# A Perceiver layer on one core: the token stage without a register loop, fc2 and b2 stacked along the contraction, the first norm's statistics earlier

### What does this kernel compute?

```python
x = x + relu(softmax(ln(x) @ (ctx @ W.T + b).T) @ ctx @ W.T + b)    # per batch, 512 context rows
q, k = rope(ln(x) @ Wq.T), rope(ln(x) @ Wk.T)                       # rounded to bf16
o = exp(causal(q @ k.T / sqrt(512))).sum(-1)                        # one number a token
x = x + relu(o @ fc1_w.T + fc1_b) @ fc2_w.T + fc2_b                 # fc1: 1 -> 16, fc2: 16 -> 512
e = argmax(ln(x) @ Wg + bg)                                         # 16 experts, at most 128 tokens each
x = x + gate * (relu(buf[e] @ W1[e] + b1[e]) @ W2[e] + b2[e])       # 512 -> 2048 -> 512
```

### Which lines change?

- The token stage has no register loop: all 18 steps are written out.
- fc2 and its operand are split into three bf16 parts each. The 16 rows of fc2 stand several times along the contraction of 128, in the parts that GROUP_PART gives, beside the parts of the hidden tile, and the bias takes three rows. One bf16 matmul takes the place of one float32 matmul. VectorE splits fc2 once, and the hidden tile in every step with four dependent operations (`split_inner`).
- fc2's matmul stands behind the first quarter of the next tile's attention product, no longer ahead of the transposes.
- b2's high and low half stand along the contraction, so one matmul takes the place of two for each expert.
- The statistics of the first norm come ahead of the maximum of the scores on VectorE, and its Newton steps ahead of the third norm's on GpSimd.
- The tables of fc1 and fc2 come padded from DRAM, in place of being zeroed and partly loaded.

```diff
+GROUP_PART = np.array([0, 1, 2, -1, 0, 1, 0, -1])
...
-        b2_split = carve(D).bitcast(F16).rearrange("p (s n) -> p s n", s=2)
+        b2_split = carve(D // 2).bitcast(F16)
...
         def each_step(eng, step):
-            for i in range(-1, 4):
-                step(i, i // 2, i % 2, True, True, i >= 0, i >= 1, i >= 2)
-            with eng.Fori(2, TILES // 2 - 1) as k:
-                for p in range(2):
-                    step(2 * k + p, k, p, True, True, True, True, True)
-            for i in range(TILES - 2, TILES + 2):
-                step(i, i // 2, i % 2, False, i < TILES - 1, i < TILES, i <= TILES, True)
+            for i in range(-1, TILES + 2):
+                step(i, i // 2, i % 2, i < TILES - 2, i < TILES - 1, 0 <= i < TILES, 1 <= i <= TILES, i >= 2)
...
-                sp.wait_ge(zeroed, 3)
-                sp.dma_start(fc1_rows[:, 0:INNER], fc1_w.partition_broadcast(P)).then_inc(padded, 16)
-                sp.dma_start(fc1_bias[0:INNER, :], fc1_b).then_inc(padded, 16)
-                sp.dma_start(fc2[0:INNER, :], fc2_t).then_inc(padded, 16)
-                sp.dma_start(fc2[32:33, :], fc2_b).then_inc(padded, 16)
+                sp.dma_start(fc1_rows[:], fc1_w.partition_broadcast(P)).then_inc(padded, 16)
+                sp.dma_start(fc1_bias[:], fc1_b).then_inc(padded, 16)
+                sp.dma_start(fc2[:], fc2_rows).then_inc(padded, 16)
...
-            sp.dma_start(b2_raw[0:E, :], b2).then_inc(b2_in, 16)
+            for at in (0, 32):
+                sp.dma_start(b2_raw[at:at + E, :], b2).then_inc(b2_in, 16)
...
-                if back2:
-                    pe.wait_ge(inner_done, i - 1)
+
+                def fc2_step():
+
+                    pe.wait_ge(inner_split, 4 * (i - 1))
                     pe.wait_ge(pre_done, min(i, TILES) if straight else i)
-                    pe.matmul(of_ps[:, :], inner[:], fc2[:], start=True, stop=True).then_inc(fc2_done, 1)
+                    if straight and i == 2:
+                        pe.wait_ge(fc2_split, 8)
+                    pe.matmul(of_ps[:, :], inner_parts[:], fc2_parts[:], start=True, stop=True).then_inc(fc2_done, 1)
                     rest(2)
+
+                if back2 and not cur:
+                    fc2_step()
...
+                        if back2 and c == 0:
+                            fc2_step()
...
-                            pe.matmul(y_ps[:, :], sel, b2_split[:, 0], start=True, stop=False)
-                            pe.matmul(y_ps[:, :], sel, b2_split[:, 1], start=False, stop=False)
+                            pe.matmul(y_ps[:, :], sel, b2_split, start=True, stop=False)
...
+                    after(act, inner_split, 4 * (i - 2))
                     act.activation(inner[:], small_ps[:, H1:H1 + P], ACT.Relu, bias=fc1_bias[:]).then_inc(inner_done, 1)
...
-            dve.memset(fc1_rows[:], 0.0).then_inc(zeroed, 1)
-            dve.memset(fc1_bias[:], 0.0).then_inc(zeroed, 1)
-            dve.memset(fc2[:], 0.0).then_inc(zeroed, 1)
...
+            def split_inner(t):
+
+                at = 4 * t
+                dve.wait_ge(inner_done, t + 1)
+                after(dve, fc2_done, t)
+                dve.tensor_copy(inner_parts[:], inner[:]).then_inc(inner_split, 1)
+                alone(dve, inner_split, at + 1)
+                dve.tensor_tensor(masked[64:P, :], inner[64:P, :], inner_parts[64:P, :], ALU.subtract
+                                  ).then_inc(inner_split, 1)
+                alone(dve, inner_split, at + 2)
+                dve.tensor_copy(inner_parts[64:P, :], masked[64:P, :]).then_inc(inner_split, 1)
+                alone(dve, inner_split, at + 3)
+                dve.tensor_tensor(inner_parts[96:P, :], masked[96:P, :], inner_parts[96:P, :], ALU.subtract
+                                  ).then_inc(inner_split, 1)
+
+            def split_fc2():
+
+                rest = x1[:, 1]
+                mid, low = (row[:, 0, n * (D // 2):(n + 1) * (D // 2)].bitcast(BF16) for n in range(2))
+                dve.wait_ge(padded, 16 * 3)
+                dve.tensor_copy(fc2_parts[:], fc2[:]).then_inc(fc2_split, 1)
+                dve.wait_ge(fc2_split, 1)
+                dve.tensor_tensor(rest, fc2[:], fc2_parts[:], ALU.subtract).then_inc(fc2_split, 1)
+                dve.wait_ge(fc2_split, 2)
+                dve.tensor_copy(mid, rest).then_inc(fc2_split, 1)
+                dve.wait_ge(fc2_split, 3)
+                dve.tensor_tensor(low, rest, mid, ALU.subtract).then_inc(fc2_split, 1)
+                dve.tensor_scalar(fc2_parts[:], fc2_parts[:], is_high, None, ALU.mult).then_inc(fc2_split, 1)
+                dve.wait_ge(fc2_split, 5)
+                dve.scalar_tensor_tensor(out=fc2_parts[:], in0=mid, scalar=is_mid, in1=fc2_parts[:], op0=ALU.mult,
+                                         op1=ALU.add).then_inc(fc2_split, 1)
+                dve.wait_ge(fc2_split, 6)
+                dve.scalar_tensor_tensor(out=fc2_parts[:], in0=low, scalar=is_low, in1=fc2_parts[:], op0=ALU.mult,
+                                         op1=ALU.add).then_inc(fc2_split, 2)
...
+                if ahead2 and not starting:
+                    stats_ahead()
                 if cur:
...
+                    split_inner(i - 2)
...
+                    split_fc2()
                 if straight and i >= TILES:
 
                     chunk_low(0, SPLIT[0] if i == TILES else SPLIT[2])
-                if ahead2 and not starting:
-                    stats_ahead()
...
+                if ahead2 and not (isinstance(i, int) and i == -1):
+                    rstd(0, i + 2, mv[:, 0])
                 if back2 and not (isinstance(i, int) and i == TILES + 1):
                     rstd(2, i - 2, row[:, p, D:D + 2])
-                if ahead2 and not (isinstance(i, int) and i == -1):
-                    rstd(0, i + 2, mv[:, 0])
...
+    p = np.arange(P)
+    fold = np.where(p < 64, p % 32, -1)
+    columns = np.stack([p, fold, GROUP_PART[p // INNER] == 0, GROUP_PART[p // INNER] == 1, GROUP_PART[p // INNER] == 2], 1)
+    columns[48:51, 2:] = np.eye(3)
+    f32 = np.concatenate([np.eye(P, dtype=np.float32), mask, desc, columns.astype(np.float32)], 1)
...
+    used = GROUP_PART >= 0
+    fc1_w = np.where(np.repeat(used, INNER), np.tile(a("L0_attn_fc1_w").reshape(INNER), P // INNER), 0)
+    fc1_b = np.where(np.repeat(used, INNER), np.tile(a("L0_attn_fc1_b").reshape(INNER), P // INNER), 0)
+    fc1_b[48:51] = 1
+    fc2_rows = np.where(np.repeat(used, INNER)[:, None], np.tile(a("L0_attn_fc2_w").T, (P // INNER, 1)), 0)
+    fc2_rows[48:51] = a("L0_attn_fc2_b")
```

More of the change, by code:

```diff
@@ L52, with program @@
 RESTS = ((9, 2, 0, 0, 5, 6, 0), (4, 2, 18, 11, 5, 38, 7))
+GROUP_PART = np.array([0, 1, 2, -1, 0, 1, 0, -1])
 PB, H1 = 0, 128
 RT, PX = 0, 16
-def program(nc, x, ctx, ctx_tr, w_nat, w_t, wq_t, wk_t, b_row, b_col, fc1_w, fc1_b, fc2_t, fc2_b, wg, bg,
+def program(nc, x, ctx, ctx_tr, w_nat, w_t, wq_t, wk_t, b_row, b_col, fc1_w, fc1_b, fc2_rows, wg, bg,
             w1, b1, w2, b2, consts, consts16, out):
@@ L124, in program @@
         x3_t = sb("x3_transposed", [P, 2, C, P], F16)
-        cst = sb("tables_f32", [P, 2 * P + E + 1], F32)
+        cst = sb("tables_f32", [P, 2 * P + E + 5], F32)
         ident, mask = cst[:, 0:P], cst[:, P:2 * P]
-        desc, p_index = cst[:, 2 * P:2 * P + E], cst[:, 2 * P + E:2 * P + E + 1]
+        desc = cst[:, 2 * P:2 * P + E]
+        p_index, p_fold, is_high, is_mid, is_low = (cst[:, 2 * P + E + n:2 * P + E + n + 1] for n in range(5))
         cst16 = sb("tables_bf16", [P, 2 * D + 2 * P], BF16)
@@ L136, in program @@
         fc1_bias = sb("fc1_bias", [P, 1], F32)
-        fc2 = sb("fc2", [P, D], F32)
+        fc2 = sb("fc2_raw", [P, D], F32)
+        fc2_parts = sb("fc2_parts", [P, D], BF16)
+        inner_parts = sb("inner_parts", [P, P], BF16)
         wg_raw = sb("wg_raw", [P, C, E], F32)
@@ L208, in program @@
         small_lo = sem("small_lo")
-        zeroed = sem("zeroed")
+        fc2_split = sem("fc2_split_steps")
         padded = sem("padded")
@@ L258, in program @@
         inner_done = sem("inner_done")
+        inner_split = sem("inner_split_steps")
         fc2_done = sem("fc2_done")
@@ L596, in step @@
                     if straight and i == 2:
-                        pe.wait_ge(padded, 16 * 4)
+                        pe.wait_ge(padded, 16 * 3)
                     pe.matmul(small_ps[:, H1:H1 + P], fc1_rows[:], exp_t[:], start=True, stop=True).then_inc(h1_done, 1)
@@ L766, in step @@
                     act.wait_ge(h1_done, i - 1)
-                    after(act, fc2_done, i - 2)
-                    if straight and i == 2:
-                        act.wait_ge(zeroed, 4)
+                    after(act, inner_split, 4 * (i - 2))
                     act.activation(inner[:], small_ps[:, H1:H1 + P], ACT.Relu, bias=fc1_bias[:]).then_inc(inner_done, 1)
@@ L866, in _ @@
             rows_hi(0)
-            act.wait_ge(b2_in, 16)
```

(24 more changed lines are left out.)

### Where does the old version spend its time?

The page is one execution under the profiler, slowest core; times in us unless marked ns, Lnnn a source line. Parts: engine busy times, 40 slices in busy tenths (PEclk is TensorE's granted clock), DMA queues, the critical chain, the costliest instruction groups (busy, mean ns, idle before and its releaser), DMA issues.

```text
span 823.6 us, 20494 instructions
## 1 busy us (share of the span) xinstructions
PE 788.4 (96%) x7831; PEld 519.6 (63%) x7831; DVE 539.9 (66%) x1161; ACT 396.0 (48%) x647; POOL 142.6 (17%) x380
## 2 busy tenths in 40 slices
PE   5899999999999999999889999999999999999995
PEld 3456666666665666565437767667777766677763
DVE  2265666665566656656776777757788777777880
ACT  2343333333333333334426666656666766766670
POOL 2211123333222223311220000001101010011110
PEclk9999999999999999999999999999999999999999
DMA  9999665566555655555259999949999999999930
GB/s 349 386 352 378 251 252 212 203 235 247 217 211 193 242 218 191 228 216 235 72 193 337 375 384 384 366 169 365 349 379 374 369 389 360 389 350 366 388 131 13
DMA packets 46661, 232.99 MB, mean 283 GB/s; under 512 B 9030, under 2 KB 9158, under 8 KB 22035
## 3 DMA queue, kind: packets, MB, share of 16 engines
q1 hardware_dynamic: 42770, 223.36, 72.0%
q0 software_dynamic: 3840, 8.93, 2.8%
HBM read 219.12 MB, written 16.84 MB: 286 GB/s over the span
## 4 chain that ended last, share of the span: by engine, by line
PE 76%; POOL 7%; DVE 6%; issue 5%; ACT 2%; DMA 2%; POOLq 1%; DVEq 0%; SPq 0%; ACTq 0%
PE out_fc_ps L710 13%; PE scores_ps L539 7%; PE out_fc_ps L509 5%; PE out_fc_ps L511 5%; PE out_fc_ps L510 5%; PE q_routing_ps L509 4%; PE q_routing_ps L511 4%; PE q_routing_ps L510 4%; PE k_self_scores_ps L511 4%; PE k_self_scores_ps L510 4%; PE k_self_scores_ps L509 4%; PE u_att_ps L622 3%; PE out_fc_ps L607 2%; PE transposes_a_ps L518 2%; PE u_att_ps L509 2%
## 5 line engine op out<-in xcount | busy, mean ns | idle before, releaser
L880 DVE SCALAR_TENSOR_TENSOR ions_then_split_chunks<-raw_weights,ions_then_split_chunks 128x2048 f16<-128x2048 f32 x64 | 145.4, 2285 | 57.7 <-ACT ions_then_split_chunks L837 57.3
L837 ACT ACTIVATE ions_then_split_chunks<-raw_weights 128x2048 f16<-128x2048 f32 x64 | 120.3, 1934 | 0.0
L509 PE MATMUL q_routing_ps<-ctions_then_expert_tiles,ions_then_split_chunks 128*128 128x128 f16 x512 | 87.8, 220 | 0.0
L510 PE MATMUL q_routing_ps<-ctions_then_expert_tiles,ions_then_split_chunks 128*128 128x128 f16 x512 | 87.7, 219 | 0.0
L511 PE MATMUL q_routing_ps<-ctions_then_expert_tiles,ions_then_split_chunks 128*128 128x128 f16 x512 | 87.7, 219 | 0.0
L880 DVE SCALAR_TENSOR_TENSOR text_then_split_chunks<-ntext_then_raw_weights,text_then_split_chunks 128x2048 f16<-128x2048 f32 x32 | 72.8, 2288 | 7.1 <-ACT text_then_split_chunks L837 7.1
L1191 POOL DMA_INDIRECT out<-ctions_then_expert_tiles x16 | 27.9, 1746 | 280.4 <-DVE ctions_then_expert_tiles L1123 165.6
L856 ACT ACTIVATE ctions_then_expert_tiles<-q_routing_ps,ctions_then_expert_tiles 128x128 f32<-128x128 f32 x128 | 37.4, 398 | 76.2 <-PE q_routing_ps L511 76.2
L856 ACT ACTIVATE ctions_then_expert_tiles<-k_self_scores_ps,ctions_then_expert_tiles 128x128 f32<-128x128 f32 x128 | 36.9, 382 | 56.2 <-PE k_self_scores_ps L511 56.2
L837 ACT ACTIVATE text_then_split_chunks<-ntext_then_raw_weights 128x2048 f16<-128x2048 f32 x32 | 61.3, 1935 | 0.0
L710 PE MATMUL out_fc_ps<-ntext_then_raw_weights,ctions_then_expert_tiles 128*128 128x512 f32 x128 | 56.3, 592 | 0.0
(11 more groups left out here) (208 smaller groups left out, 2174.3 us busy)
## 6 DMA issues: line engine op xcount, KB each, us to landing
raw_weights<-w SPq DMA_DIRECT2D x64, 1024.0 KB, 7.1
ntext_then_raw_weights<-w SPq DMA_DIRECT2D x48, 1024.0 KB, 7.0
ntext_then_raw_weights<-ctx_tr SPq DMA_DIRECT2D x16, 1024.0 KB, 6.7
ntext_then_raw_weights<-ctx SPq DMA_DIRECT2D x16, 1024.0 KB, 6.8
text_then_split_chunks<-ctx_tr SPq DMA_DIRECT2D x16, 1024.0 KB, 6.7
text_then_split_chunks<-ctx SPq DMA_DIRECT2D x16, 1024.0 KB, 6.8
text_then_split_chunks<-w SPq DMA_DIRECT2D x16, 1024.0 KB, 10.0
slot_table<-rows_for_slots SPq DMA_DIRECT2D x16, 258.0 KB, 10.8
```

The source lines that it names most:

```text
L509: pe.matmul(out_ps, left[0], right[0], start=first, stop=False)
L510: pe.matmul(out_ps, left[0], right[1], start=False, stop=False)
L837: act.activation(w_split[kk][:, 0], raw[kk], ACT.Copy, scale=WS).then_inc(w_hi[kk], 1)
L880: dve.scalar_tensor_tensor(out=dst, in0=src, scalar=scale, in1=high, op0=ALU.mult, op1=ALU.subtract).then_inc(done, 1)
```

### How fast was the old version?

| | |
|---|---|
| time, median of 3 runs | 825.41 us (825.31 to 825.5) |
| the profiled execution's own time | 825.31 us |
| its span in the trace | 823.6 us |
| TensorE (PE) busy | 788.4 us, 96% of the span |
| VectorE (DVE) busy | 539.9 us, 66% |
| ScalarE (ACT) busy | 396.0 us, 48% |
| GpSimd (POOL) busy | 142.6 us, 17% |
| PE's share of the chain that ended last | 76% |
| mean granted TensorE clock | 0.993 of full speed |

### Faster or slower?

About level: a run takes 0.45% more time than it did.

| | before | after |
|---|---|---|
| time, median | 825.31 us (824.67 to 825.5, 5 runs) | 829.27 us (827.2 to 830.24, 5 runs) |
| ratio to before, 95% interval | | 1.0045 (1.003 to 1.0061) |
| the profiled execution's own time, and its span | 825.31, 823.6 us | 828.24, 826.5 us |
| TensorE busy | 788.4 us | 776.3 us |
| VectorE busy | 539.9 us | 555.9 us |

The kernel became slower by 0.45%. TensorE's recorded busy time is 12 us shorter (fc2's 16 matmul records are missing from this trace, so a part of that is not real), and the program takes 4 us longer.

What follows compares the result with a forecast made beforehand. TensorE was taken to set the pace. Gains of 5.5 (fc2), 2 (first norm) and 3.5 (b2), less 1.5 (third norm) and 1.5 (tables, split, drain), gave 8 us: 817.4 us, range 811 to 823.5, 8 times in 10.

Steps and rivals of the forecast that it cites:

- the statistics' move forward: Token stage: statistics ahead of the scores' maximum push the normalised tile back by some 0.1 us a tile.
- All costs at start and end: Larger fc tables, their split on VectorE and the drain: a cost of about 1.5 us together.
- the way to end slower: About 829 us if late rows, VectorE ahead of the softmax's maximum and TensorE waits for the third norm coincide; slower 0.08.
- its first condition: In the first tiles the rows for the next norm land late and VectorE stands in front of the softmax's maximum.
- its second: The third norm's later start makes TensorE wait over 0.6 us in each tile.
- The hidden tile's split: Token stage: four dependent steps and the later fc2 delay the third norm, about 0.1 us a tile, 1.5 us.
- The loop: Token stage: removing the register loop gains about 0, since TensorE is already busy for 98.96 of 100 us.
- The first norm's move in steady steps: Token stage: moving the first norm forward removes the 0.19 us wait before the transposes, about 2 us in all.
- fc2 was priced at 0.37 us a tile: Token stage: transposes start 0.69 us earlier, less 0.10 and 0.22; 0.37 us a tile, 5.5 us over 15 tiles.
- b2 was priced at 3.5 us: Expert stage: one b2 matmul goes for each of 16 experts, 16 x 0.22 = 3.5 us.

### Why was the prediction wrong?

Forecast were 817.4 us, with 811 to 823.5 as the range, and a gain; measured were 829.27 us and a loss of 0.45%.

**The main cause: VectorE waits at the start for rows that come late.** The change puts the statistics of the first norm, which need the rows of the tile two steps ahead, in front of the maximum of the current scores. In steady steps these rows are there. In step 0, where the transfers are full (DMA busy for 1.01 of the stretch from 20 to 45 us, 379 GB/s), they were issued at 19.7 us and landed only when VectorE had stood 7.98 us for them, at 31.5 us; for the last 5.8 us of that the scores were ready. The maximum of tile 0 came at 32.3 instead of 25.9 us. While it waited, TensorE idled 4.9 us before its next matmuls, and its clock fell from 2.4 to 1.2 GHz (mean 0.52 of full speed from 31.7 to 41.9 us, 1.00 before). So the attention product of tile 0 took 6.31 us for 16 records where it had taken 3.65. Tile 1 was 9.4 us late. With the statistics forward alone, all else as before, the kernel took 830.88 us. With them put back in step 0 alone the clock stayed full, but the same wait (7.91 us) came in step 1, tile 1 was as late, and the time was 828.45 us. With them put back in steps 0 to 2, all else as changed, tile 1 was on time and the kernel took 820.06 us, 9.2 us below the changed kernel (8.3 us when each is held against the runs of before beside it). The Trainium skill, "Perfetto Trace Analysis", section "Tensor Engine Instruction (MATMUL, LD_WEIGHTS)", says that VectorE, ScalarE and GpSimd work strictly in order; the trace agrees, since the maximum started 0.1 us after the last operation of the statistics did, though the last matmul of the scores had ended at 25.75 us (before the change it started at 25.9 us). The Trainium skill's "TensorE: Matmul & The Clock Gate", section "Back-to-back issue gap", gives a cold matmul (at the lower clock) about twice the step of a warm one; the trace agrees, since the 6.31 against 3.65 us are a factor of 1.73 at a mean granted clock of 0.57 over these matmuls, and 1 / 0.57 is 1.75.

**The step that failed.** The prediction priced the statistics' move forward by a steady step, at 0.1 us a tile, and put VectorE's wait for the rows in the first steps at nothing in its sum. All costs at start and end (larger tables, the split of fc2, the drain) stood at 1.5 us together. Measured were 9.4 us at the start, through that wait, and 5.3 us in the drain. The trace of before had the price: there VectorE got these rows at 30.93 us, 5 us behind the maximum of tile 0 at 25.90, so a maximum that stands behind the statistics comes 5.9 us later (an estimate from these rows, with 0.9 us for the statistics themselves). The prediction had named the late rows only as the way to end slower, at 829 us. That way came true in its first condition; its second, a wait for the third norm of over 0.6 us in each tile, did not: the steady steps became shorter. That the time came out near 829 us is luck: the drain's loss and the loop's gain, which that way doesn't name, made it up.

**The drain.** The hidden tile's split, four dependent operations of VectorE, had been counted as 0.1 us a tile for its effect on the third norm. In the last two tiles TensorE has nothing to do ahead of fc2, and its waits for the split, with fc2's own unrecorded matmul, were 2.8 and 2.2 us (2.5 and 2.0 us without it, in the trace of another run that records it). With an unsplit float32 fc2 in these two tiles the drain took 49.6 us in place of 54.2, and the kernel 2.9 us less. About 2 of the 5.3 us are not the split by itself: in the two runs that left the drain as changed but put more of the statistics back it took 52.6 and 52.4 us, at a mean clock of 0.94 and 0.97, against 54.4 us at 0.91 in the changed kernel. What lowered its clock there was not tried.

**The loop.** The prediction gave its removal 0, since TensorE was already busy for 98.96 of 100 us. Written out alone, the token stage made the kernel 3.9 us faster. The looped steps of before were on average 23.41 us apart, the written-out ones 23.04. In the loop every dependent operation of the Newton chains on GpSimd (one-element steps that turn a norm's variance into its scale) started about 0.2 us after the one ahead of it had ended; written out, after about 0.1 us. So the first norm came some 2 us earlier in the step, and TensorE's wait for it went: its transposes for that norm followed the ones before them after 2.98 us instead of 3.24 to 3.33.

**The first norm's move in steady steps.** The prediction gave it 2 us beside the other parts, from the 0.19 us that the trace shows as a wait; in ten looped steps the wait cost 3.7 us. The move removes the wait that writing out also removes: the steps are 23.05 us apart with the move alone in the loop and 23.04 with the loop written out alone. With the loop written out it gave nothing in these steps (22.69 us a step with and without it), so what it changed lies in the first steps.

**What fc2 and b2 brought in the end.** The changed kernel with the statistics put back in steps 0 to 2 (820.06 us, ratio 0.9946, 0.9925 to 0.9966) is not clearly faster than the kernel before with nothing but the loop written out (820.82 us, ratio 0.9952, 0.9941 to 0.9964). The profiles of the two show why. fc2 gained some 0.35 us in each of 13 steps, 4.6 us; between the maxima of tiles 1 and 2, where the split of fc2 now stands ahead of the first norm's statistics, 4.0 us were lost (24.58 against 20.57 us, with the clock at 0.93 against 1.00). The rest, with b2, gained 3.5 us, and the drain lost 3.5.

**What was right.** fc2 was priced at 0.37 us a tile; the written-out steps went from 23.04 to 22.69 us, 0.35 us. That the sum came out is partly luck. It let the normalised tile hold back the transposes, 0.27 and 0.10 us, and priced fc2 at 0.22 us. In the changed kernel that tile is ready 0.4 us before its transposes; in its place TensorE waits 0.25 us for ScalarE's copy of the transposed softmax, which fc2 had covered, and fc2 takes 0.32 us: 0.96 - 0.25 - 0.32 = 0.39. b2 was priced at 3.5 us; the first to the last b2 matmul, 15 experts, took 354.6 us before (444.8 to 799.4) and 351.3 after (451.2 to 802.5), 0.22 us an expert.

### What carries over to other kernels?

An operation that moves forward in an in-order engine carries its wait with it: before moving it, look up in the trace when its input lands in the first steps, not only in a steady step. Two parts of a change that remove the same wait don't add up, so price each with the other in place. A busy share of 99% is no proof that a loop is free: here a chain on another engine, made longer by the loop, ended just too late for the busy one.

### What did the runs show of the hardware that was not expected?

- A dependent operation on one element per partition (128x1) on GpSimd in the register loop started 0.18 to 0.22 us after the end of the one ahead of it; written out, about 0.1 us. The loop's form waits for a register's value and increments one more semaphore at each step; which of the two costs the time was not tried.
- This wait cost more than its length: a maximum 6.4 us late in tile 0 became a first sum of the next tile 8.6 us late (53.83 against 45.23 us). In between, the attention product alone took 2.66 us longer, at a mean clock of 0.57 against 1.00.
